# Tile-by-tile first pair in the early coupling blocks, and a re-shared end, in an eight-core macaron layer

## The edit

Two independent parts. (1) In phase A, blocks 0 and 1, for every coupling cycle after the first, the first pair of feature tiles is handled one tile at a time: multiply, add (VectorE) and gelu (ScalarE) on 128 x 512 instead of 128 x 1024, and layer 2 waits for each of the two tiles. Order and place of the fillers on VectorE are unchanged. (2) At the end, ScalarE spreads all quarters of tiles 0, 1 and 2 and the first two quarters of tile 3, in the order 0, 1, 3, 2, with the first quarter of tile 0 ahead of the last tanh; VectorE spreads two quarters of tile 3 instead of four; the tiles are combined in the order 0, 1, 3, 2; tile 2 is combined and stored in two column halves.

```diff
--- before.py
+++ after.py
@@ -49,6 +49,7 @@
 
 
 LAST = NB - 1
+QUARTERS = ((0, 2, 1, 3), (1, 3, 2, 4), (2, 0, 2, 4), (3, 1, 1, 3))
 HT = T // 2
 
 
@@ -122,6 +123,11 @@
 
 def qk_key(n):
     return "QK", QK_ORDER[n // 16][n % 16 // 8], n // 16, n % 8
+
+
+def single_first(ph, b):
+
+    return ph == "A" and b < 2
 
 
 def part(table, k, place, first=0):
@@ -420,6 +426,7 @@
     tkl_ok = sig("tkl_ok")
     tql_ok = sig("tql_ok")
     tqa_ok = sig("tqa_ok")
+    half_ok = sig("half_ok")
     tqp_ok = sig("tqp_ok")
     row_ok = sig("row_ok")
 
@@ -540,7 +547,9 @@
             steps = [(kt, et) for kt in range(L2_ALL) for et in range(4)]
             steps += [(kt, et) for et in range(4) for kt in range(L2_ALL, DT)]
             for kt, et in steps:
-                if kt % 2 == 0 and et == 0:
+                if kt < 2 and et == 0 and k > 0 and single_first(ph, b):
+                    te.wait_ge(*h1_ok.at((ph, b, k, 0, kt)))
+                elif kt % 2 == 0 and et == 0:
                     te.wait_ge(*h1_ok.at((ph, b, k, kt // 2)))
                 if (ph, b, k, kt, et) == ("C", 0, 0, 4, 0):
                     te.wait_ge(*w2c_ld.at("w2"))
@@ -995,6 +1004,12 @@
             i.then_inc(*tq_ok.up((ph, b, tt)))
 
         def gelu1(ph, b, k, p):
+            if p == 0 and k > 0 and single_first(ph, b):
+                for i in range(2):
+                    s.wait_ge(*pre_ok.at((ph, b, k, 0, i)))
+                    s.activation(out=ffn[ph]["h1"][:, i, :], in_=ffn[ph]["p1"][:, i, :],
+                                 func=AF.Gelu).then_inc(*h1_ok.up((ph, b, k, 0, i)))
+                return
             if k == 0:
                 s.wait_ge(*freed_at(("UV", ph, b, 3 * (2 * p + 1) + 1)))
                 src = pair(uv_buffers(ph, b)[0], p)
@@ -1139,6 +1154,18 @@
             s.activation(out=thc[:, k, 2 * h:2 * h + 2], in_=ps[:, bk, HT:HT + 2], func=AF.Tanh,
                          scale=0.5, bias=b4h).then_inc(bank_free[bk], 1)
 
+        def last_quarters(tt, first, end):
+            if first == 0:
+                s.wait_ge(*tkl_ok.at(tt // 2))
+                s.wait_ge(*xr_7_ld[tt].at("ld"))
+            sc = tk[:, LAST % 2]
+            for q, src, m, a in QUARTERS[first:end]:
+                i = s.activation(out=tq_7c[:, tt, q * 256:(q + 1) * 256],
+                                 in_=xr_7[:, tt, src * 256:(src + 1) * 256], func=AF.Identity,
+                                 scale=sc[:, m, tt:tt + 1], bias=sc[:, a, tt:tt + 1])
+                if q % 2 == 1:
+                    i.then_inc(*tqa_ok.up((tt, q // 2)))
+
         def last_cycles():
             for k in range(3):
                 for h in range(2):
@@ -1152,20 +1179,17 @@
                     last_gelu3(k, h)
                     if not first:
                         last_gelu1(*nxt, 1)
+                    if (k, h) == (2, 1):
+                        last_quarters(0, 0, 1)
                     last_tanh(k, h)
                     if not first:
                         last_gelu1(*nxt, 2)
                         last_gelu1(*nxt, 3)
 
-            for tt in range(3):
-                s.wait_ge(*tkl_ok.at(tt // 2))
-                s.wait_ge(*xr_7_ld[tt].at("ld"))
-                sc = tk[:, LAST % 2]
-                for q, src, m, a in ((0, 2, 1, 3), (1, 3, 2, 4), (2, 0, 2, 4), (3, 1, 1, 3)):
-                    i = s.activation(out=tq_7c[:, tt, q * 256:(q + 1) * 256],
-                                     in_=xr_7[:, tt, src * 256:(src + 1) * 256], func=AF.Identity,
-                                     scale=sc[:, m, tt:tt + 1], bias=sc[:, a, tt:tt + 1])
-                i.then_inc(*tqa_ok.up(tt))
+            last_quarters(0, 1, 4)
+            last_quarters(1, 0, 4)
+            last_quarters(3, 0, 2)
+            last_quarters(2, 0, 4)
 
         def elu(b, which, et):
             n = qk_index(which, b, et)
@@ -1435,6 +1459,11 @@
                                         "p (a t) -> p a t", t=128)[:, :, 32 * q:32 * q + 32])
             i.then_inc(*ctr_ok.up((ph, b)))
 
+        def ahead_of(ph, b, k):
+            for kind, which, g in fillers(ph, b, k - 1, 2)[:2]:
+                if kind == "UV":
+                    uv_group(ph, which, g)
+
         def coupled(ph, b, k):
 
             u, vv = uv_buffers(ph, b)
@@ -1448,7 +1477,16 @@
             term = p1 if k == 1 else u
             if k == 1:
                 v.wait_ge(*freed_at(("UV", ph, b, NG - 1)))
-            for op, p in COUPLED:
+            if single_first(ph, b):
+                for i in range(2):
+                    v.tensor_tensor(out=term[:, i, :], in0=vv[:, i, :], in1=ffn[ph]["cbf"][:, :],
+                                    op=ALU.mult).then_inc(*mul_ok.up((ph, b, k, 0, i)))
+                    v.wait_ge(*mul_ok.at((ph, b, k, 0, i)))
+                    v.tensor_tensor(out=p1[:, i, :], in0=p1[:, i, :], in1=u[:, i, :],
+                                    op=ALU.add).then_inc(*pre_ok.up((ph, b, k, 0, i)))
+            for op, p in COUPLED[2:] if single_first(ph, b) else COUPLED:
+                if (op, p) == ("mult", 1) and single_first(ph, b):
+                    ahead_of(ph, b, k)
                 if op == "mult":
                     i = v.tensor_tensor(out=pair(term, p), in0=pair(vv, p), in1=c, op=ALU.mult)
                     i.then_inc(*mul_ok.up((ph, b, k, p)))
@@ -1457,10 +1495,7 @@
                     i = v.tensor_tensor(out=pair(p1, p), in0=pair(p1, p), in1=pair(u, p), op=ALU.add)
                     i.then_inc(*pre_ok.up((ph, b, k, p)))
                 if (op, p) == ("add", 0):
-
-                    for kind, which, g in fillers(ph, b, k - 1, 2)[:2]:
-                        if kind == "UV":
-                            uv_group(ph, which, g)
+                    ahead_of(ph, b, k)
 
         def turn(ph, b):
 
@@ -1583,7 +1618,7 @@
                             op0=ALU.add).then_inc(*tkl_ok.up(h))
 
         def spread_tile(x, t, sc, tt):
-            for q, src, m, a in ((0, 2, 1, 3), (1, 3, 2, 4), (2, 0, 2, 4), (3, 1, 1, 3)):
+            for q, src, m, a in QUARTERS[2:]:
                 i = v.tensor_scalar(out=t[:, q * 256:(q + 1) * 256],
                                     in0=x[:, src * 256:(src + 1) * 256],
                                     scalar1=sc[:, m, tt:tt + 1], scalar2=sc[:, a, tt:tt + 1],
@@ -1607,9 +1642,18 @@
             spread_tile(xr_7[:, tt, :], tq_7c[:, tt, :], tk[:, LAST % 2], tt).then_inc(*tql_ok.up(tt))
 
         def last_combine(tt):
-            v.wait_ge(*(tqa_ok if tt < 3 else tql_ok).at(tt))
+            v.wait_ge(*tqa_ok.at((tt, 0 if tt == 3 else 1)))
+            if tt == 3:
+                v.wait_ge(*tql_ok.at(tt))
             combine_tile(xr_7[:, tt, :], tq_7c[:, tt, :], tk[:, LAST % 2],
                          tt).then_inc(*x_ok.up(("C", 4 * LAST + tt)))
+
+        def last_combine_by_halves(tt):
+            v.wait_ge(*tqa_ok.at((tt, 1)))
+            for i in range(2):
+                c = slice(i * 512, (i + 1) * 512)
+                combine_tile(xr_7[:, tt, c], tq_7c[:, tt, c], tk[:, LAST % 2],
+                             tt).then_inc(*half_ok.up(i))
 
         def last_cycles():
             token_couplings("C", LAST - 1)
@@ -1629,9 +1673,9 @@
             last_scalars(1)
             last_spread(3)
             last_combine(0)
+            last_combine(1)
             last_combine(3)
-            last_combine(1)
-            last_combine(2)
+            last_combine_by_halves(2)
 
         def elu(b, which, et):
 
@@ -2271,8 +2315,14 @@
                 load_tiles("C", b)
         load_last()
         for b, tt in ((LAST - 1, 0), (LAST - 1, 1), (LAST - 1, 2), (LAST - 1, 3), (LAST, 0),
-                      (LAST, 3), (LAST, 1), (LAST, 2)):
+                      (LAST, 1), (LAST, 3)):
             store_last(b, tt)
+        for half_ in range(2):
+            c = slice(half_ * 512, (half_ + 1) * 512)
+            i = 4 * LAST + 2
+            q.wait_ge(*half_ok.at(half_))
+            q.dma_start(out=out[i * 128:(i + 1) * 128, c],
+                        in_=xr_7[:, 2, c]).then_inc(*last_st.up((i, half_), 16))
         q.wait_ge(*last_st.now())
         for tt in range(NTT):
             q.wait_ge(*xr_st[tt].at(xr_item("C", 4 * (LAST - 2) + tt)))
```

## What the kernel has to compute

```python
def _L0_ffn_ref(x, ...):                      # B, S, DIM = 4096, 1024; 3 cycles
    gf = _global_net(x.mean(axis=1, keepdims=True), ...)
    out = x
    for _ in range(NUM_CYCLES):
        tf = _coupling_net(out, ...)          # 1024 -> 1024 -> 512 -> 256 -> 1, gelu, sigmoid
        combined = 0.7 * gf + 0.3 * tf
        coupling = BASE_COUPLING + adaptive_range * (combined - 0.5) * 2.0
        out = out + coupling * _twist(out)    # [p_r, -p_i, -o_r, o_i] of the four quarters
    return out

x = x + 0.5 * _L0_ffn_ref(_layernorm(x), ...)
x = x + _L0_attn_ref(_layernorm(x), ...)
x = x + 0.5 * _L0_ffn_ref(_layernorm(x), ...)
return x
```

## The kernel as it stood

| what | value |
|---|---|
| time, three runs | 1617.67, 1618.69, 1698.26 us (median 1618.69) |
| the profiled execution's own time | 1617.67 us |
| its span, slowest core (core 5) | 1616.1 us; the other cores 1605.1 to 1614.6 us |
| mean granted clock of the cores | 0.993 to 0.996 |
| busy: PE, DVE, ACT, POOL | 1556.5 (96%), 1093.2 (68%), 952.2 (59%), 407.8 us (25%) |
| chain that ended last | PE 79%, DMA 6%, DVE 6%, issue 4%, POOL 2%, ACT 2% |
| layer 2 of phase A (L549, h_a) idle before it, until a gelu (L1006) came | 6.1 us in 7 waits, in all of the kernel |
| end of the span: DMA rate in eight slices of 0.65 us, 1609.6 to 1614.8 | 383, 402, 414, 395, 408, 402, 421, 377 GB/s, then 13 and 0 |
| stores of the result out of SyncE's queue, from issue to landing | 2.8 us median, 512 KB each |

### One profiled run, no edit

How to read it: one execution, slowest core, us unless ns; L and a number is a source line. 1 busy time by engine, 2 the same in 40 slices (tenths; PEclk the granted TensorE clock), 3 DMA queues, 4 the chain that set the end, 5 groups by cost and what they waited for, 6 DMA issues and landing times.

```text
span 1616.1 us, 28117 instructions; the slowest of 8 cores (1605.1 to 1616.1 us)
## 1 busy us (share of the span) xinstructions
PE 1556.5 (96%) x8096; PEld 728.5 (45%) x8096; DVE 1093.2 (68%) x1959; ACT 952.2 (59%) x1467; POOL 407.8 (25%) x919
## 2 busy tenths in 40 slices
PE   5998999999988999999999999999999999999995
PEld 2453444444433444444444444444444444444454
DVE  6868676566564774757576675767464687777778
ACT  3776787775786743352534152443515677777877
POOL 3540332321322440311313040402231001111125
PEclk9999999999999999999999999999999999999998
DMA  9885167263198943232323133332333113354225
GB/s 233 183 247 108 56 143 167 89 153 98 59 175 205 265 132 79 80 104 85 124 81 125 45 124 72 118 79 87 90 118 78 27 53 105 105 131 122 85 81 209
DMA packets 156995, 190.83 MB, mean 118 GB/s; under 512 B 112816, under 2 KB 118960, under 8 KB 155568
## 3 DMA queue, kind: packets, MB, share of 16 engines
q1 hardware_dynamic: 135600, 109.08, 26.3%
q0 software_dynamic: 21248, 79.97, 16.9%
HBM read 101.21 MB, written 77.59 MB: 111 GB/s over the span
## 4 chain that ended last, share of the span: by engine, by line
PE 79%; DMA 6%; DVE 6%; issue 4%; POOL 2%; ACT 2%; DVEq 0%; ACTq 0%; POOLq 0%; SPq 0%
PE ps L549 14%; PE ps L631 14%; PE ps L533 13%; PE ps L620 7%; PE ps L715 6%; PE ps L730 6%; PE ps L752 6%; PE ps L559 4%; PE ps L606 3%; DMA x_d<-xr 2%; PE ps L669 2%; DMA xt<-xn_d 1%; PE ps L734 1%; DVE bnq L1321 1%; DMA x_ring<-hs 1%
## 5 line engine op out<-in xcount | busy, mean ns | idle before, releaser
L549 PE MATMUL ps<-h_a,w 128*128 128x512 bf16 x768 | 171.5, 379 | 7.2 <-ACT h_a L1006 6.1
L954 ACT ACTIVATE xtok<-xr,st_nmr,st_r 128x1024 bf16<-128x1024 f32 x32 | 39.7, 1240 | 230.8 <-POOL st_nmr L1937 230.5
L549 PE MATMUL ps<-h_c,w 128*128 128x512 bf16 x672 | 149.9, 379 | 0.8 <-ACT h_c L1006 0.8
L1176 ACT ACTIVATE ebuf<-ps 128x512 bf16<-128x512 f32 x128 | 76.0, 594 | 118.1 <-PE ps L631 95.4
L1641 DVE TENSOR_SCALAR ebuf<-ebuf 128x512 bf16<-128x512 bf16 x128 | 69.5, 543 | 108.9 <-ACT ebuf L1176 108.5
L1885 POOL TENSOR_SCALAR tmp<-mv 128x1 f32<-128x1 f32 (+2 forms) x59 | 13.5, 229 | 494.6 <-DVE mv L1324 489.5
L533 PE MATMUL ps<-xt,w 128*128 128x512 bf16 x512 | 132.1, 381 | 0.6 <-DVE u_a L1347 0.6
L1204 ACT ACTIVATE s_bf<-s_f 128x512 bf16<-128x512 f32 x208 | 120.9, 619 | 12.1 <-PE ps L734 12.1
L1673 DVE TENSOR_TENSOR s_f<-s_f,ps 128x512 f32<-128x512 f32 x192 | 119.5, 678 | 0.0
L549 PEld LDWEIGHTS ps<-h_a,w 128*128 128x128 bf16 x768 | 73.6, 98 | 101.5 <-issue 18.0
L620 PE MATMUL ps<-wvo,xt 128*128 128x512 bf16 x512 | 114.2, 383 | 5.3 <-DMA xt<-xn_d 5.3
(11 more groups left out here) (276 smaller groups left out, 3020.3 us busy)
## 6 DMA issues: line engine op xcount, KB each, us to landing
x_d<-xr POOLq DMA_DIRECT2D x60, 512.0 KB, 3.3
xr<-x_d SPq DMA_DIRECT2D x60, 512.0 KB, 3.7
x_ring<-hs SPq DMA_DIRECT2D x32, 512.0 KB, 10.9
xn_d<-xtok POOLq DMA_DIRECT2D x64, 256.0 KB, 3.7
xr<-hs SPq DMA_DIRECT2D x28, 512.0 KB, 5.3
out<-xr POOLq DMA_DIRECT2D x24, 512.0 KB, 3.5
sk_d<-sk SPq DMA_DIRECT2D x6, 1024.0 KB, 4.6
out<-xr SPq DMA_DIRECT2D x8, 512.0 KB, 2.8
```

The lines of the kernel that those rows point to most:

```text
L549: i = te.matmul(out=ps[:, bks[et], :], lhsT=w2[:, kt, et * 128:(et + 1) * 128], rhs=ffn[ph]["h1"][:, kt, :], start=(kt == 0), stop=(kt == ...
L1176: s.activation(out=ebuf[:, n % 2, :], in_=ps[:, bk, :], func=AF.Exp).then_inc(*e_ok.up(n))
```

## A guess before measuring

TensorE, 96% busy, was taken to bound nearly all of the kernel; +0.7 us for the early blocks and -0.5 us for the end gave +0.2 us, so 1618.4 us, range 1615.8 to 1620.6 us.

## Measured

New time over old: 1.0129, so slower.

The changed kernel took 1640.09, 1639.53, 1788.79 and 1732.31 us (median 1686.2), the kernel before beside it 1618.18 us (median of four, 1617.48 to 1698.26). The ratio is 1.0129 with a 95% interval of 1.0099 to 1.0159. That ratio rests on the two runs at 1640 us; the two longer ones, in which the four cores of one die were at a mean clock of 0.88 to 0.92, and the 1698 us of before are left out of it.

The account below looks back on a forecast made before the run.

Parts of the forecast that it names:

- the sum: Whole kernel: the early blocks' +0.7 us and the end's -0.5 us together, +0.2 us, no measurable difference.
- Part one, the early blocks: Block 0, cycles two and three: first wait about 1 us shorter, pair 1 0.36 us later; about +0.7 us in all.
- nothing in block 1: Early blocks: block 1's cycles lose nothing, since ScalarE and the fillers hold the pairs there.
- Part two, the end: End of kernel: VectorE saves two quarters ahead of the first combine, the end follows 0.6 us earlier; about -0.5 us.
- as late as before: End of kernel: the halved last tile is combined by 1612.4 us, no later than before.
- The quarter ahead of the last tanh: End of kernel, ScalarE: holding the last tanh back may cost 0.1 us.
- VectorE catches up before pair 1: Early blocks, faster side: the first wait's 1 us is kept in three cycles, about 1615 us; no separate chance given.
- The rival on the slower side: Four cycles pay 0.36 us, extra gelus hold ScalarE, last store no earlier: about 1621 us; no separate chance given.

## Review

### Why the prediction missed the measured time

The prediction was 1618.4 us in a range of 1615.8 to 1620.6 us, "no measurable difference"; 1640 us and a ratio of 1.0129 (1.0099 to 1.0159) were measured.

**The main cause of the measured outcome is TensorE's granted clock on two of the eight cores, not the kernel's work.** In the profiled run cores 6 and 7 were at 0.81 from about 136 to 290 us, did 578 matmuls there where core 5 did 685, which is 24 us of core 5's rate, and ended at 1637.1 and 1638.5 us; the other six ended at 1609.7 to 1615.1 us. In the other run at 1640 us it was cores 0 and 1. The metric is the slowest core, so one such pair sets the time, and all four executions of that measurement had at least a pair of cores at a lower clock. The changed kernel, run twelve times again beside the kernel before, came to 0.9994 of it (0.9979 to 1.0009), and twelve times on another chip to 1.0015 (0.9986 to 1.0043). The unchanged kernel had an event of the same size, at 1635.13 us with cores 0 and 1 at 0.971 and 0.973 (cores 2 and 3 at 0.988 and 0.985). What remains of the 1.3% when it is measured again is nothing that the total can show.

The Trainium skill, "TensorE: Matmul & The Clock Gate", section "Seeing it yourself", tells of a peak-current limit that takes a whole die to 13/16 of the clock once three of its cores run dense matmuls. The level agrees, 13/16 being 0.8125 against the 0.81 of the rows; the reach does not, as here cores 4 and 5 of the same die stayed at 1.00 in that stretch, and in 98 of the 130 later executions, all with eight cores busy, no core's mean was below 0.985.

**The step that failed** is the last one, from the sum to the time and its range: time after = time before + 0.2 us takes both kernels at the same clock on all cores. Already the three times of before, 1617.67, 1618.69 and 1698.26 us, said that an execution can take 5% more with no change in the code; the sum stood on the first two alone and put nothing for the third, and the range of 4.8 us had no room for a comparison in which only disturbed executions of one side come up. What the runs showed in its place is a term of 24 us, TensorE's clock on one pair of cores.

**Part one, the early blocks, +0.7 us forecast: +1.00 us measured** (72.83 to 73.83 us from cycle two's coupling row of block 0 to block 1's transposes, within 0.05 us on every core whose clock stayed up). The mechanism held in block 0: splitting the first pair brings layer 2's first start forward by 0.96 us (from 3.61 to 2.65 us behind the coupling row; about 1 forecast) and puts pair 1 off by 0.33 us (0.36 forecast), since VectorE needs 1.73 us for four single operations and 1.40 for two on a pair; cycle three of block 0 lost the same 0.33 us, as forecast. With all four pairs split on VectorE the loss grew to 2.6 us on the cores whose clock stayed up (75.47 us), and the kernel took 1.0020 of the time before (1.0007 to 1.0033). The term that was wrong is "nothing in block 1", where ScalarE and the fillers were said to hold the pairs: block 1's cycle two lost 0.33 us too (21.46 to 21.79 us), on ScalarE. Its split gelu stands between the gelus of layers 2 and 3 of block 0's cycle three, and puts those of layer 3, for which TensorE waits, 0.32 us off. Cycle three of block 1 lost nothing (27.25 us before and after), as forecast.

**Part two, the end, -0.5 us forecast: -0.46 us measured** (11.91 to 11.45 us from the last tanh to the end, 32 cores each). The first combine starts 0.67 us earlier (0.6 forecast), and VectorE ends 0.1 us later than before (8.17 us behind the tanh against 8.07; "as late as before" was said). The quarter ahead of the last tanh, forecast at 0.1, cost nothing: the tanh starts 0.34 us behind the start of the matmuls that it waits for, in both kernels. But from the first combine to the end of the span the new end takes 0.22 us more (8.92 us against 8.70), so the end does not follow the first combine in full, as was forecast. That -0.5 and -0.46 lie so close is in part luck: the 0.1 us that was not paid and the 0.22 that was not forecast offset each other in part.

The sum of both is +0.54 us where +0.2 was forecast: the sign is right and the sum small, 0.03% of a time whose executions, with no core's mean clock below 0.985, spread from 1614 to 1630 us. That the total of the repeats stays by the forecast 1618.4 us (median 1618.59 in the first repeat) bears out only that the effect is small. **The rival "VectorE catches up before pair 1"** (about 1615 us) fell by the same rows: it has no slack to catch up in. The rival on the slower side (about 1621 us) was nearer in its mechanism: it had all four cycles pay and ScalarE held by the extra gelus, and three of four cycles paid. Its last store did land earlier, though, and its price was not covered: four times 0.36 us on 1618.2 is 1619.6, and no row stood for the rest.

What stays open: what brings a pair of cores to 0.81 in one execution and not in the next, and whether this change alters its odds (7 of 24 against 15 of 70 in the repeats, all four of four at first, which at the repeats' rate of 22 of 94 has a probability of 0.003 if executions are independent). A pair alone, the rest of its die at 0.993 or more, came up three times, always in the changed kernel (3 of 28 executions with the first measurement, against none of the 70 of the kernel before whose clocks are on record beside the repeats); a comparison picked out afterwards and on so few shows nothing, but it is where to look. Also open is what takes the 0.22 us behind the first combine.

### What to carry to other kernels

Read the cores before the code: if most cores end where they ended before and a pair is 24 us late at a lower granted clock, the change has not been measured yet; run both kernels again in turn before explaining anything. A fill of TensorE's first wait is worth nothing if the engine that feeds it has no slack: find the row that ends the second wait, here VectorE's multiplies and adds, and ask whether the split makes that row longer. Effects of half a microsecond on 1600 are read as distances between two rows on each core and not from the total: in the early blocks these repeat within 0.05 us from core to core, at the end of the kernel, with its stores, only within 0.6 us, so that it takes a mean over many cores.

### What the runs showed of the hardware

- A pair of cores alone can sit at a granted clock of 0.81 for some 155 us and then return to 1.00 (cores 6 and 7 of the profiled run of the changed kernel). The means of other executions, of both kernels, show more of it: a whole die at means between 0.81 and 0.97, or the whole chip (one execution of the changed kernel had all eight cores at 0.81 and took 1910.8 us, one of the kernel before had one die at 0.81 and took 1910.0).
- The two cores of a pair (0 and 1, 2 and 3, 4 and 5, 6 and 7) go together: in all 32 of the 130 later executions in which a core's mean clock was below 0.985, the means of the two cores of each pair were within 0.005 of each other.
- In that stretch a 128x512 matmul took 436 ns in the rows, 379 at full clock.
- Behind layer 2's waits the clock sometimes falls to 0.50. With the old first blocks this added 0.87 to 1.08 us to cycle two on 5 of 24 cores of profiled runs, behind a wait of 2.3 us; with the first pair split (longest wait 1.96 us) it was on none of 30, and with all pairs split on 5 of 8, behind a wait of 2.09 us, by 1.42 us. If this is no chance, the change gives a fifth of a microsecond back on average (5 x 1.0 / 24, an estimate), and its early part costs about 0.8 us and not 1.00; that the shorter waits are the reason is not shown.
